# One transpose for the maxima of eight heads, picked by constant key rows

**Trace summary.** The page is one execution under the profiler, slowest core; times in us unless marked ns, Lnnn a source line. Parts: engine busy times, 40 slices in busy tenths (PEclk is TensorE's granted clock), DMA queues, the critical chain, the costliest instruction groups (busy, mean ns, idle before and its releaser), DMA issues.

```text
span 99.1 us, 1912 instructions; the slowest of 8 cores (98.0 to 99.1 us)
## 1 busy us (share of the span) xinstructions
PE 86.9 (88%) x670; PEld 52.5 (53%) x670; DVE 79.5 (80%) x194; ACT 56.7 (57%) x92; POOL 37.9 (38%) x86
## 2 busy tenths in 40 slices
PE   1999686999999999999999999989998959987750
PEld 0335354536247445648648887777866524333530
DVE  3794799988746894999999765986979978999961
ACT  5032977998979937855104089596438417427320
POOL 6312014361160199593059902610179352600000
PEclk9999999999999999999999999999999999999999
DMA  2858989998888000000000000000000000000011
GB/s 62 120 127 168 261 179 277 300 274 241 218 197 265 30 0 3 0 0 0 3 0 0 0 7 0 0 7 0 0 0 0 7 3 0 0 0 0 0 53 53
DMA packets 7945, 7.08 MB, mean 71 GB/s; under 512 B 960, under 2 KB 7872, under 8 KB 7936
## 3 DMA queue, kind: packets, MB, share of 16 engines
q1 hardware_dynamic: 7936, 6.96, 27.5%
HBM read 6.70 MB, written 0.26 MB: 70 GB/s over the span
## 4 chain that ended last, share of the span: by engine, by line
PE 66%; DVE 22%; issue 5%; ACT 4%; POOL 1%; POOLq 0%; DVEq 0%
PE pair L514 16%; PE pair L544 8%; PE pair L301 6%; DVE neg_maxA L1100 6%; PE pair L495 4%; PE pair L439 3%; PE pair L570 3%; PE pair L566 3%; DVE qscale L1212 3%; PE pair L618 2%; PE pair L600 2%; PE pair L533 2%; PE pair L502 2%; PE pair L434 2%; PE pair L484 2%
## 5 line engine op out<-in xcount | busy, mean ns | idle before, releaser
L301 PE MATMUL pair<-onesb 128*128 128x512 bf16 x38 | 12.2, 461 | 2.9 <-POOL identb L811 2.1
L710 ACT ACTIVATE PA<-pair 128x1024 f32<-128x1024 f32 x12 | 12.0, 1024 | 2.7 <-PE pair L570 2.1
L1100 DVE TENSOR_REDUCE neg_maxA<-pair 128x8 f32<-128x1024 f32 x8 | 9.3, 1218 | 0.4 <-PE pair L465 0.4
L733 ACT ACTIVATE tB<-pair,route_half 128x128 f32<-128x128 f32 x16 | 4.6, 368 | 8.3 <-PE pair L514 7.4
L301 PEld LDWEIGHTS pair<-onesb 128*128 128x128 bf16 x38 | 4.1, 115 | 8.3 <-issue 5.6
L544 PE MATMUL pair<-w2T,PA 128*128 128x256 f32 x36 | 8.3, 381 | 0.0
L514 PE MATMUL pair<-w1T,xTB 128*128 128x512 f32 x16 | 7.6, 599 | 0.0
L514 PE MATMUL pair<-w3T,xTB 128*128 128x512 f32 x16 | 7.5, 592 | 0.0
L544 PEld LDWEIGHTS pair<-w2T,PA 128*128 128x128 f32 x36 | 6.6, 190 | 0.8
L673 ACT ACTIVATE QA<-pair 128x1024 bf16<-128x1024 bf16 (+1 forms) x8 | 6.3, 813 | 1.0 <-PE pair L452 0.5
L903 POOL TENSOR_TENSOR f<-f,f_scales 128x512 f32<-128x512 f32 x4 | 5.4, 1379 | 1.2 <-DVE f_scales L1075 1.2
(11 more groups left out here) (198 smaller groups left out, 211.6 us busy)
## 6 DMA issues: line engine op xcount, KB each, us to landing
w1T<-in_w1T SPq DMA_DIRECT2D x1, 1024.0 KB, 10.1
w3T<-in_w3T SPq DMA_DIRECT2D x1, 1024.0 KB, 15.3
w2T<-in_w2T SPq DMA_DIRECT2D x1, 1024.0 KB, 14.3
f<-in_f1T SPq DMA_DIRECT2D x1, 1024.0 KB, 12.3
f<-in_f2T SPq DMA_DIRECT2D x1, 1024.0 KB, 9.0
x<-in_x SPq DMA_DIRECT2D x2, 128.0 KB, 2.7
WqT<-in_WqT SPq DMA_DIRECT2D x1, 256.0 KB, 10.1
WoutT<-in_WoutT SPq DMA_DIRECT2D x1, 256.0 KB, 7.0
```

What stands on the lines that cost most here:

```text
L301: nc.tensor.matmul(self.banks(part)[:, 0:BANK], onesb[:], onesb[:].unsqueeze(1).broadcast_to([P, BANK // P, P]), start=True, stop=True)
L710: op(dst[:, 8 * j:8 * (j + 1), :], ps[:].rearrange("p (h t) -> p h t", t=P), ACT.Exp, scale=scale).then_inc(S[name][s.tile], 1)
L733: ins = op(tB[u][:, (e0 + i) * HID:(e0 + i + 1) * HID], ps[:, i * HID:(i + 1) * HID], ACT.Tanh, scale=rt["half"][u][:, e0 + i:e0 + i + 1])
L1100: v.tensor_reduce(nm, ps[:].rearrange("p (h t) -> p h t", t=P), FREE, ALU.max, negate=True).then_inc(S["maxA"][u], 1)
```

**Starting point.**

| what | before |
|---|---|
| median of 3 runs | 101.25 us (101.09 to 101.26) |
| profiled execution, its own time | 100.89 us |
| span of the slowest core in it | 99.1 us (cores 98.0 to 99.1) |
| TensorE busy | 86.9 us (88%), with 12.2 us of 38 filler matmuls |
| VectorE busy | 79.5 us (80%) |
| ScalarE busy | 56.7 us (57%) |
| GpSimd busy | 37.9 us (38%) |
| granted TensorE clock | 1.00 in every stretch |

**Reference program.**

```python
x = x + xattn0(layernorm(x), ctx, ctx)      # 32 query heads, 8 key heads of 8
x = x + experts(layernorm(x), ...)          # top 2 of 8 experts, and a shared one
x = x + xattn1(layernorm(x), ctx, Wq, Wkv, Wout)
x = x + ternary_ffn(layernorm(x), w1, w2)   # quantised activations and weights
# xattn1: 16 heads of 16
qh, kh, vh = heads(q @ Wq.T), *heads(split(latent_kv @ Wkv_expand.T))
scores = where(causal, qh @ kh.T / sqrt(16), lowest)
out = softmax(scores) @ vh                  # then out @ Wout.T
```

**Change tried.** The key stack grows from 98 to 128 columns a head: behind the 96 columns of parts stand 32 constant columns, which for head h are one at 96 + h and 112 + h and zero elsewhere. The parts of the negated maxima go into a small array of their own, `NM`, 32 columns wide for the 16 heads, one plane for each half of the heads. C5 transposes one plane in one transpose, and its 32 rows are copied beside the first pass's transposed stack, the same rows for each of the eight heads; the key's constant rows pick the two that belong to the head. GpSimd sets the constants (Z3), where VectorE set the old ones (Z). All four lists of steps, the bank assignments and the fillers are rewritten.

```diff
-KM0, KM1 = K0 + 2, K1 + 2
+KM0 = K0 + 2
...
     "tensor": """
-        K2/1@7 K1/0@4 A1.0/0@0 A1.1/0@6 A2.0/0@4 A1.0/1@7 A2.1/0@0 A1.1/1@6 A3.0/0@2 A2.2/0@4 A4.0/0@0 A2.0/1@6 A2.3/0@2
...
-        A5.1/0@0 A3.1/1@5 A6.0/0@1 A3.2/1@6 A4.1/1@2 A3.3/1@4 A6.1/0@5 A4.2/1@6 A4.3/1@0 K2/0@4 A5.0/1@3 A5.1/1@2 B1/0@0
+        K1/0@7 K2/0@6 A1.0/0@2 K2/1@4 A2.0/0@0 A1.1/0@2 A2.1/0@6 A3.0/0@1 A2.2/0@6 A4.0/0@2 A3.1/0@0 A1.0/1@5 A2.3/0@2
...
     "gpsimd": """
-        Z0/0 A0/0 A0/1 A2.0/0 A2.1/0 KV/0 A2.2/0 A2.3/0 A2.0/1 A2.1/1 Z1/0 A2.2/1 A2.3/1 B0/0 Z2/0 SA1/0 B0/1 K3/1 K3/0
+        A0/0 Z1/0 Z3/0 A0/1 KV/0 A2.0/0 A2.1/0 K3/0 Z0/0 A2.2/0 A2.3/0 A2.0/1 A2.1/1 A2.2/1 A2.3/1 B0/0 Z2/0 SA1/0 B0/1
...
     "vector": """
-        A0/0 Z/0 A0n/0 KS/0 A0/1 A1l/0 A0n/1 K2/1 K1/0 A1l/1 A2.0/0 A2.1/0 A3.0/0 A2.2/0 A2.3/0 A2.0/1 A2.1/1 A2.2/1
-        A3.0/1 A2.3/1 A3.1/1 A6.0/0 A3.3/1 A6.1/0 B0/0 B0n/0 B1/0 A6.0/1 A6.1/1 K2/0 B2/0 B0/1 B2s/0 B3/0 B0n/1 B1/1
+        A0/0 Z/0 A0n/0 KS/0 A1l/0 A0/1 A1.0/0 K2/0 A2.0/0 A0n/1 A2.1/0 A1l/1 A2.2/0 A2.3/0 K2/1 A2.0/1 A1.1/1 A2.1/1
+        A5.0/0 A2.2/1 A2.3/1 A6.0/0 A3.2/1 A6.1/0 B0/0 A3.3/1 A5.0/1 B0n/0 B1/0 A6.0/1 K3.1/0 B2/0 B2s/0 A6.1/1 B0/1
...
 FILL = """
-    K2/1:16 A1.0/0:1 A2.0/0:3 C8/1:2 C10/1:1 D2.0/0:2 D1/1:8 D2.0/1:2 D3.0/0:3
+    K1/0:16 A3.0/0:2 A2.0/1:1 C1/1:1 C3.0/1:2 C8/0:1 C8/1:2 C9/1:3 C10/1:1 D2.0/0:2 D1/1:7 D2.0/1:2 D3.0/0:6
...
-        KSC = each("key_stackC", [P, H1, KM1], BF16)
-        QSC = each("query_stackC", [P, H1, KM1], BF16)
-        KC = each("KC", [KM1, H1, P], BF16)
+        KSC = each("key_stackC", [P, H1, P], BF16)
+        QSC = each("query_stackC", [P, H1, K1], BF16)
+        NM = each("max_parts", [P, 2, P], BF16)
+        KC = each("KC", [P, H1, P], BF16)
...
+        def maxima(ps):
+            return ps[:].bitcast(BF16)[K1:, 0:P].unsqueeze(1).broadcast_to([P - K1, H1 // 2, P])
...
             def C5(s, u, j):
+                ps, full = s.fill()
                 s.wait("nmC", j + 1)
-                turn_heads(s, QSC[u], j * H1 // 2)
+                transpose(bf(ps)[:, 0:P], NM[u][:, j, :], identb[:]).then_inc(full, 1)
 
             def C6(s, u, j):
...
-                scores(ps, maskT, KM1, KC[u], QC[u], j).then_inc(full, 1)
+                scores(ps, maskT, P, KC[u], QC[u], j).then_inc(full, 1)
...
             def C5(s, u, j):
                 ps = s.read()
-                copied(s, QC[u][:, 8 * j:8 * j + 8, :].rearrange("p h t -> p (h t)"), ps[:].bitcast(BF16)[0:KM1], f"QmC{j}")
+                copied(s, QC[u][K1:, 8 * j:8 * j + 8, :], maxima(ps), f"QmC{j}")
...
+            def Z3(s, u):
+                for k in KSC:
+                    chain(g.memset(k[:, :, K1:], 0.0))
+                    for i in range(2):
+                        chain(g.memset(k[:].rearrange("p h w -> p (h w)")[:, K1 + H1 * i:(H1 - 1) * (P + 1) + K1 + H1 * i + 1:P + 1], 1.0))
+                chain(g.memset(NM[0][:].rearrange("p j w -> p (j w)"), 0.0))
+                g.memset(NM[1][:].rearrange("p j w -> p (j w)"), 0.0).then_inc(once["KSC_set"], 1)
...
             def C4(s, u, j):
                 s.wait("maxC", j + 1)
-                hi, lo = (QSC[u][:, 8 * j:8 * (j + 1), K1 + i] for i in range(2))
+                hi, lo = (NM[u][:, j, K1 + H1 * i + 8 * j:K1 + H1 * i + 8 * (j + 1)] for i in range(2))
                 two_parts(s, nmC[u][:, 8 * j:8 * (j + 1)], hi, lo, "nmC")
...
-                for q in QSC:
-                    chain(v.memset(q[:, :, K1:], 0.0), wait=False)
-                for k in KSC:
-                    last = v.memset(k[:, :, K1:], 1.0)
-                last.then_inc(once["KSC_set"], 1)
```

More of the change, by code:

```diff
@@ L91 @@
     "tensor": """
-        K2/1@7 K1/0@4 A1.0/0@0 A1.1/0@6 A2.0/0@4 A1.0/1@7 A2.1/0@0 A1.1/1@6 A3.0/0@2 A2.2/0@4 A4.0/0@0 A2.0/1@6 A2.3/0@2
-        A3.1/0@4 A3.2/0@5 A4.1/0@2 A2.1/1@0 A3.3/0@4 A2.2/1@6 A4.2/0@2 A3.0/1@5 A4.3/0@0 A5.0/0@4 A2.3/1@6 A4.0/1@2
-        A5.1/0@0 A3.1/1@5 A6.0/0@1 A3.2/1@6 A4.1/1@2 A3.3/1@4 A6.1/0@5 A4.2/1@6 A4.3/1@0 K2/0@4 A5.0/1@3 A5.1/1@2 B1/0@0
-        A6.0/1@7 A6.1/1@5 B2/0@0 B3/0@2 B4/0@4 S1.0/0@0 B5.0/0@7 B5.1/0@2 B1/1@6 S1.1/0@3 B2/1@6 B3/1@0 B5.2/0@4
-        B6.0/0@3 B6.1/0 B4/1@6 B5.0/1@0 B5.1/1@2 K3.0/0@5 C1/0@4 B6.0/1@0 B5.2/1@2 C2/0@6 K3.1/0@7 B6.1/1 C3.0/0@2
@@ new lines @@
+        A4.1/0@6 A2.0/1@0 A3.2/0@5 A1.1/1@2 A3.3/0@3 A4.2/0@4 A2.1/1@6 A5.0/0@0 A4.3/0@2 A2.2/1@4 A2.3/1@6 A3.0/1@1
+        A3.1/1@0 A5.1/0@3 A6.0/0@5 A4.0/1@0 A4.1/1@2 A3.2/1@7 A6.1/0@6 A3.3/1@5 K3.0/0@1 A4.2/1@6 A5.0/1@2 A4.3/1@4
+        K3.1/0@3 A6.0/1@7 B1/0@2 A5.1/1@5 B2/0@2 A6.1/1@4 B3/0@6 B4/0@2 B5.0/0@1 B5.1/0@4 S1.0/0@0 B1/1@7 B6.0/0@1
+        B5.2/0@2 B2/1@5 S1.1/0@4 B6.1/0 B3/1@6 B4/1@2 B5.0/1@0 C1/0@4 B5.1/1@1 S2/0@6 C2/0@4 B6.0/1@5 B5.2/1@1 C3.0/0@3
+        C3.1/0@2 B6.1/1 C4.0/0@0 K3.0/1@2 C4.1/0@4 C1/1@2 K3.1/1@0 C5.0/0@1 C2/1@7 C6.0/0@4 C5.1/0@0 C3.0/1@2 C3.1/1@6
@@ L101 @@
+        C6.1/0@0 C4.0/1@2 C4.1/1@4 C7.0/0@7 C7.1/0 C5.0/1@3 C8/0@5 C5.1/1@1 C6.0/1@2 C9/0@6 C6.1/1@0 C10/0@7 C7.0/1@2
+        C7.1/1 C8/1@1 C9/1@0 C10/1@7 D1/0@5 D2.0/0@5 D2.1/0@2 D1/1@4 D2.0/1@0 D2.1/1@3 D3.0/0@4 D3.1/0@2 D4/0@6 D3.0/1@1
+        D3.1/1@0 D4/1@3
         """,
     "scalar": """
-        A1h/0 K2/1 A1h/1 A1.0/0 A1.1/0 A1.0/1 A1.1/1 A4.0/0 A3.1/0 A3.2/0 A4.1/0 A3.3/0 A4.2/0 A4.3/0 A5.0/0 A4.0/1
-        A5.1/0 A3.2/1 A4.1/1 A4.2/1 A4.3/1 A5.0/1 A5.1/1 K2/0 S1.0/0 B2/0 S1.1/0 B3/0 B4/0 S2.0/0 B2/1 S2.1/0 B5.2/0
@@ L105 @@
-        B3/1 B4/1 C2/0 K3.0/0 K3.1/0 C3.0/0 C3.1/0 K3.0/1 C1/1 C2/1 C5.0/0 K3.1/1 C6.0/0 C6.1/0 C7/0 C5.1/1 C6.0/1
-        C6.1/1 C7/1 C9/1 G/0 D1/0 D2.0/0 D2.1/0 D1/1 D2.0/1 D2.1/1 D3.0/0 D3.1/0 D3.0/1
+        A1h/0 K1/0 K2/0 K2/1 A1.1/0 A1h/1 A3.0/0 A4.0/0 A3.1/0 A1.0/1 A4.1/0 A3.2/0 A3.3/0 A4.2/0 A4.3/0 A3.0/1 A3.1/1
+        A5.1/0 A4.0/1 A4.1/1 A4.2/1 A4.3/1 A5.1/1 B2/0 S1.0/0 S1.1/0 B3/0 K3.0/0 B4/0 B5.1/0 B2/1 S2.0/0 S2.1/0 B3/1
+        B4/1 B5.1/1 C2/0 B5.2/1 K3.0/1 C1/1 C5.0/0 C2/1 C6.0/0 C3.0/1 C6.1/0 C7/0 C5.0/1 C5.1/1 C6.0/1 C6.1/1 C7/1 C9/1
@@ L107 @@
+        D1/0 D2.0/0 D2.1/0 D1/1 D2.0/1 G/0 D2.1/1 D3.0/0 D3.1/0 D3.1/1
         """,
     "gpsimd": """
-        Z0/0 A0/0 A0/1 A2.0/0 A2.1/0 KV/0 A2.2/0 A2.3/0 A2.0/1 A2.1/1 Z1/0 A2.2/1 A2.3/1 B0/0 Z2/0 SA1/0 B0/1 K3/1 K3/0
-        SQ1.0/0 SQ1.1/0 SQ1.2/0 C0/0 SQ1.3/0 SA2/0 C0/1 SQ2.0/0 C4.0/0 C4.1/0 C4.0/1 C4.1/1 SQ2.1/0 SQ2.2/0 SQ2.3/0 D0/0
-        D0/1
+        A0/0 Z1/0 Z3/0 A0/1 KV/0 A2.0/0 A2.1/0 K3/0 Z0/0 A2.2/0 A2.3/0 A2.0/1 A2.1/1 A2.2/1 A2.3/1 B0/0 Z2/0 SA1/0 B0/1
+        C0/0 SA2/0 K3/1 SQ1.0/0 SQ1.1/0 SQ2.0/0 SQ1.2/0 C0/1 C4.0/0 SQ2.1/0 C4.1/0 C4.0/1 C4.1/1 SQ2.2/0 SQ1.3/0 SQ2.3/0
@@ L112 @@
+        D0/0 D0/1
         """,
     "vector": """
-        A0/0 Z/0 A0n/0 KS/0 A0/1 A1l/0 A0n/1 K2/1 K1/0 A1l/1 A2.0/0 A2.1/0 A3.0/0 A2.2/0 A2.3/0 A2.0/1 A2.1/1 A2.2/1
-        A3.0/1 A2.3/1 A3.1/1 A6.0/0 A3.3/1 A6.1/0 B0/0 B0n/0 B1/0 A6.0/1 A6.1/1 K2/0 B2/0 B0/1 B2s/0 B3/0 B0n/1 B1/1
-        B5.0/0 S1.0/0 S1.1/0 B4/0 B5.1/0 SF1.0/0 B2/1 SF1.1/0 B2s/1 SF1.2/0 B6/0 C0/0 B3/1 C0n/0 B5.0/1 B5.1/1 B4/1 C1/0
-        B5.2/1 C2/0 B6/1 C0/1 C0n/1 S2/0 C4.0/0 C4.1/0 C2/1 C5.1/0 C3.0/1 C3.1/1 SF2.0/0 C4.0/1 C4.1/1 C5.0/1 C8/0
@@ L118 @@
-        SF1.3/0 C9/0 SF2.1/0 C10/0 D0/0 SF2.2/0 C8/1 D0m/0 SF2.3/0 D0n/0 C10/1 D0/1 D0m/1 D2.0/0 D2.1/0 D0n/1 D2c.0/0
-        D2c.1/0 D2.0/1 D2d.0/0 D2.1/1 D2d.1/0 D2c.0/1 D2c.1/1 D2d.0/1 D2d.1/1 D4/0 D3.1/1 D4/1
+        A0/0 Z/0 A0n/0 KS/0 A1l/0 A0/1 A1.0/0 K2/0 A2.0/0 A0n/1 A2.1/0 A1l/1 A2.2/0 A2.3/0 K2/1 A2.0/1 A1.1/1 A2.1/1
+        A5.0/0 A2.2/1 A2.3/1 A6.0/0 A3.2/1 A6.1/0 B0/0 A3.3/1 A5.0/1 B0n/0 B1/0 A6.0/1 K3.1/0 B2/0 B2s/0 A6.1/1 B0/1
+        B3/0 B0n/1 B5.0/0 B4/0 B1/1 B5.2/0 S1.0/0 B2/1 B6/0 C0/0 S1.1/0 B2s/1 C0n/0 B3/1 B5.0/1 C1/0 B4/1 C2/0 S2/0
@@ L120 @@
+        C3.0/0 C3.1/0 B6/1 C0/1 C4.0/0 C0n/1 C4.1/0 K3.1/1 C2/1 C5.1/0 SF2.0/0 C3.1/1 SF1.0/0 SF1.1/0 C4.0/1 C4.1/1 C8/0
+        SF1.2/0 C9/0 SF2.1/0 SF1.3/0 C10/0 D0/0 D0m/0 C8/1 D0n/0 SF2.2/0 SF2.3/0 C10/1 D0/1 D0m/1 D2.0/0 D2.1/0 D0n/1
+        D2c.0/0 D2c.1/0 D2.0/1 D2.1/1 D2d.0/0 D2d.1/0 D2c.0/1 D2c.1/1 D2d.0/1 D2d.1/1 D3.0/1 D4/0 D4/1
         """,
@@ L241, in build @@
         qrestC = each("query_restC", [P, D])
-        KSC = each("key_stackC", [P, H1, KM1], BF16)
-        QSC = each("query_stackC", [P, H1, KM1], BF16)
-        KC = each("KC", [KM1, H1, P], BF16)
-        QC = [q[0:KM1].rearrange("p h w -> p (h w)").rearrange("p (h t) -> p h t", t=P) for q in QS]
+        KSC = each("key_stackC", [P, H1, P], BF16)
+        QSC = each("query_stackC", [P, H1, K1], BF16)
+        NM = each("max_parts", [P, 2, P], BF16)
+        KC = each("KC", [P, H1, P], BF16)
+        QC = [q[:].rearrange("p h w -> p (h w)").rearrange("p (h t) -> p h t", t=P) for q in QS]
         xTC = xTB
@@ L438, in turn_heads @@
                 for i in range(H1 // 2):
-                    last = transpose(bf(ps)[0:KM1, i * P:(i + 1) * P], src[:, h0 + i, :], identb[:])
```

(22 more changed lines are left out.)

**Outcome.** New time over old: 1.0118, so slower.

The kernel became slower: 102.26 us, median of 4 runs (102.23 to 102.31), against 101.17 us in the runs of before beside it; ratio 1.0118, 95% interval 1.0098 to 1.0138. The profiled execution took 102.25 us, and its slowest core spans 100.5 us where it was 99.1 us.

What follows compares the result with a forecast made beforehand. The prediction took TensorE to bound the middle of the kernel and summed 0.8 us from the transposes and 0.5 us from the order to 1.3 us off 101.25 us. It forecast 99.9 us, between 98.5 and 101.2 us.

Steps and rivals of the forecast that it cites:

- One transpose for eight saves 0.39 us each, of which 0.8 us count: Transposes behind the maxima: four groups of eight become one each, 1.56 us in all; only the second tile's two count, 0.8 us.
- The rewritten order gives 0.5 us: Rewritten lists of steps: half of the 1.05 us of the first tile's moved key and value product counts, 0.5 us.
- the product that moved to the start: First tile's key and value product, 1.05 us in TensorE's solid middle stretch, goes to the start where matmuls fill time.
- the first maxima: First tile's maxima can begin before the second tile's query split, whose first step alone takes 0.34 us.
- The copies keep their 1.02 us: ScalarE's copies behind the transposes should stay at 1.02 us although rows fall from 98 to 32.
- The way named to the other side: First attention's late maxima hold up TensorE some 2 us more than the transposes give, 102.2 us; chance of slower 0.16.

**Why the prediction was wrong.**

I forecast 99.9 us and faster; the kernel took 102.26 us. The main cause is the rewritten order of steps, not the new layout of the maxima: the old layout under the new order took 102.28 us against 101.24 us (ratio 1.0109), and the new layout under the old order took 101.20 us (ratio 1.0000).

1. **One transpose for eight saves 0.39 us each, of which 0.8 us count. The saving of each was right, the sum was not.** A lone transpose took 0.22 us against 0.61 us. But the layout moved the time by nothing under the old order, and by nothing under the new one (102.26 against 102.28 us). Under the old order TensorE's busy time between 60 and 70 us fell from 9.62 to 8.89 us with the time unchanged. Ahead of the second tile's last attention product stands the first tile's output product in TensorE's order, and that waited for a copy which VectorE could do only after a ternary step of 1.68 us. With that copy moved ahead the layout gave 100.39 us against 101.25 us; the move alone, with eight transposes, gave 100.81 us against 101.19 us. So the term counted as 0.8 us was 0 here and 0.3 to 0.5 us with the next wait removed. I had followed the second tile's chain and not asked which wait would end last once it was shorter.

2. **The rewritten order gives 0.5 us. This step failed outright; it cost about 1.1 us.** I priced the product that moved to the start and the first maxima, and both did move: counted from the end of the opening fillers the first maximum starts 1.3 us sooner (10.44 - 5.20 against 12.69 - 6.15 on an undisturbed core). What I didn't price is the rest of the lists. Two costs were found there, about half of the loss each.

   **The clock.** On some cores, 9 of 32 in four executions, TensorE's granted clock went to half, 1.2 GHz, from about 17 to 20 us, after a stretch in which it kept waiting for VectorE's maxima and query split (busy 2.06 of 3 and 1.48 of 2 us before the fall). Such a core is 1.2 us longer than the others, and since the slowest core is the time, one is enough. Five more fillers in those waits kept the clock on all cores and took 0.4 us off, to 101.86 us, although they cost some 0.2 us themselves; so the clock's share is about 0.6 us. It is less than 1.2 us because the longest of the spared cores follow close behind (99.5 to 100.0 us against 100.4 or 100.5 us in each execution). The old order is idle there too (busy 2.57 of 3 us from 12 to 15 us and 2.14 of 3 us from 15 to 18 us on one core) and its clock stays. Spared cores of the changed kernel were as idle as the struck ones: one was busy 2.08 of 3 and 1.39 of 2 us. What makes the difference is left open.

   **The work put ahead of the second tile's expert sum.** On undisturbed cores the changed program is 0.6 us longer. 1.32 us of the first tile's work stands ahead of the last expert products, where before it filled the second tile's wait behind them; the sum comes 1.17 us later, and the wait behind it has less to fill it (with the old layout under the new order TensorE is busy 9.32 us between 60 and 70 us, against 9.62 us). That a delay there reaches the end was shown in the kernel before: 1.3 us of TensorE time put at that place, 0.9 us of it added fillers, made it 102.59 us against 101.25 us. That the moved work is the whole of the 0.6 us is argued from this and not shown: the changed kernel was not run with that work put back. That the changed kernel lost 0.6 and not 1.2 us shows that its later part is shorter; which of its moved steps give that back was not tried.

3. **The copies keep their 1.02 us. Right.** ScalarE took 1.01 us for 32 rows as for 98.

4. **The way named to the other side: late maxima hold up TensorE by some 2 us, at 102.2 us. The time came close by luck.** The 2 us come from no row, and the time doesn't follow from them: 2 us beyond what the transposes give would be 103.25 us, and 2 us against the whole forecast gain of 1.3 us would be 101.95 us. The last maximum of the first attention did end later, by 1.1 us after the opening fillers (23.14 - 5.20 against 22.99 - 6.15). But TensorE waited less and not more: up to the second tile's expert sum it was idle 1.6 us, against 2.2 us before, on an undisturbed core. The cost through the waits was the clock, on some cores only. The other part was no wait but work in a worse place.

What I also tried as a cause and had to drop: the fillers on the second tile's query chain. Without them the kernel took 102.14 us, and undisturbed cores stayed as they were, since VectorE's queue of copies and ternary steps fills the time to the next maxima anyhow.

**What to carry to other kernels.**

When a diff brings a new data layout together with rewritten instruction lists, price them apart: run each under the other's version, for the lists can cost more than the layout gives. Work that has no hurry belongs behind the chain that has, where it fills that chain's waits; moved ahead, it is paid in full and the waits stay. Before a saving is counted, follow its chain to the next step that waits for something else, here a product held by one copy behind a ternary step.

**What the runs showed of the hardware.**

- The opening 16 filler matmuls took 4.88 to 6.25 us from core to core in one execution of the changed kernel, and the whole span moves with them: 98.4 and 99.7 us on the two cores at the ends of that range.
- A halved clock can strike some cores and spare others that run the same program in the same execution. The waits before it were short: none of those in the timeline of the first attention on the core that lost it was over 0.44 us. In the three profiled executions with a fall (the changed kernel, its order with the old layout, and the changed kernel without three fillers) the four struck cores are those whose opening fillers took 5.66 to 5.83 us; the other 20 took at most 5.51 or at least 5.93 us. So it seems to matter when the waits come and not only how long they are; no run tests this.
- A VectorE ternary step (128 x 512, two operands in SBUF) took 0.68 us with GpSimd idle. Beside GpSimd's subtractions on the same kind of data (1.27 us each when undisturbed) it depended on which began first: a step that began 0.08 us before a subtraction took 0.68 us, and the subtraction 1.74 us; a step that began 0.14 us after one took 1.68 us. The Trainium skill, "SBUF — State Buffer", Who interferes with whom, says that a VectorE instruction with two SBUF inputs contends with a GpSimd instruction that reads SBUF, and that the later one waits; the traces agree, with 1.68 against 0.68 us for the step and 1.74 against 1.27 us for the subtraction.
